# Attention with a mixture of experts: one wait for two scores, and one wait for a step's products

## What was changed

A score with an even number in its step now waits for the bank of the score after it, and a score with an odd number does not wait for a bank. The products wait for the exponentials of their step at side 0, or where a group opens, and no longer at side 1.

```diff
             def scores(s, j):
+
                 u, kt = s // T, s % T
                 n = J * s + j
-                score_bank_free("score", n)
+                if j % 2 == 0:
+                    score_bank_free("score", n + 1)
                 g, half = u // 2, u % 2
...
                 cols = slice(0, HQ) if opens else slice(side * (HQ // 2), (side + 1) * (HQ // 2))
-                pe.wait_ge(exp_done, J * (q + 1))
+                if side == 0 or opens:
+                    pe.wait_ge(exp_done, J * (q + 1))
                 if opens:
```

## What the kernel has to compute

```python
q, k, v = (shp(q), shp(k), shp(v))          # (4, 16, 1024, 8)
attn = softmax(einsum('bhsd,bhtd->bhst', q, k), axis=-1)
ctx = einsum('bhst,bhtd->bhsd', attn, v)
...
x = x + attn_branch(layernorm(x)) + expert_branch(layernorm(x))
```

## Baseline

| | |
|---|---|
| median of 3 runs | 1342.07 us (1341.71 to 1347.55) |
| the profiled execution's own time | 1343.88 us |
| span of the profile | 1342.1 us |
| TensorE matmul busy | 1281.3 us (95%) |
| VectorE busy | 1243.2 us (93%) |
| ScalarE busy | 1172.4 us (87%) |
| row maxima on VectorE (L1134), 1024 of them | 1178.2 us busy, 44.7 us idle before them |
| exponentials on ScalarE (L678), 2048 of them | 1097.6 us busy, 101.2 us idle before them |
| chain that ended last | PE 79%, DVE 15%, issue 3%, ACT 1%, DMA 1% |

### Profiler output for the unedited kernel

One profiled execution on the slowest core, in us unless ns is written; L12 is line 12 of the kernel. 1 busy time (PEld: TensorE's weight loads), 2 busy tenths in 40 slices (PEclk: granted clock), 3 DMA queues, 4 the chain that ended last, 5 costly groups with the idle time before them and its releaser, 6 DMA issues.

```text
span 1342.1 us, 31375 instructions
## 1 busy us (share of the span) xinstructions
PE 1281.3 (95%) x12608; PEld 379.4 (28%) x12608; DVE 1243.2 (93%) x1304; ACT 1172.4 (87%) x2223; POOL 244.7 (18%) x371
## 2 busy tenths in 40 slices
PE   2799999999999999999999999999999999999997
PEld 1222222332222322232222232233222232222223
DVE  6899999999999999999999999999999999999980
ACT  3179998989999899899999989898999989999996
POOL 4052004204301003301321100320430100000010
PEclk8599999999999999999999999999999999999999
DMA  6333223333223233223243222333322333222100
GB/s 174 67 84 80 45 53 68 79 61 77 71 52 62 55 63 71 74 53 61 63 86 61 63 56 50 67 81 61 76 71 53 62 56 61 62 61 63 28 4 17
DMA packets 70805, 85.57 MB, mean 64 GB/s; under 512 B 23844, under 2 KB 42148, under 8 KB 70660
## 3 DMA queue, kind: packets, MB, share of 16 engines
q1 hardware_dynamic: 64960, 69.38, 25.0%
q0 software_dynamic: 4016, 12.98, 3.3%
q10 hardware_dynamic: 1684, 1.20, 0.3%
HBM read 66.21 MB, written 14.68 MB: 60 GB/s over the span
## 4 chain that ended last, share of the span: by engine, by line
PE 79%; DVE 15%; issue 3%; DMA 1%; ACT 1%; POOL 1%; SPq 0%; POOLq 0%; ACTq 0%; DVEq 0%
PE psum L863 36%; PE psum L843 22%; PE psum L828 15%; DVE neg_max L1134 13%; PE psum L738 2%; PE psum L872 1%; PE psum L743 1%; PE psum L768 1%; DMA x_all<-in_x 1%; PE psum L788 1%; ACT p_exp L678 1%; DMA max_q<-q_parts 0%; PE psum L774 0%; DVE bn_st L948 0%; DVE ug L1074 0%
## 5 line engine op out<-in xcount | busy, mean ns | idle before, releaser
L1134 DVE TENSOR_REDUCE neg_max<-psum 128x1 f32<-128x1024 f32 x1024 | 1178.2, 1218 | 44.7 <-PE psum L828 40.5
L678 ACT ACTIVATE p_exp<-psum 128x512 f32<-128x512 f32 x2048 | 1097.6, 598 | 101.2 <-PE psum L843 56.4
L863 PE MATMUL psum<-p_exp,v_now 128*32 128x256 f32 (+1 forms) x7936 | 648.1, 398 | 5.8 <-issue 4.0
L828 PE MATMUL psum<-max_k,max_q 48*128 48x512 bf16 x2048 | 409.3, 384 | 25.9 <-DVE neg_max L1134 18.4
L843 PE MATMUL psum<-exp_q,exp_k 50*128 50x512 bf16 x2048 | 420.0, 387 | 3.2 <-ACT p_exp L678 2.8
L863 PEld LDWEIGHTS psum<-p_exp,v_now 128*32 128x32 f32 x7936 | 156.5, 108 | 389.8 <-ACT p_exp L678 337.0
L843 PEld LDWEIGHTS psum<-exp_q,exp_k 50*128 50x128 bf16 x2048 | 111.0, 92 | 438.3 <-ACT p_exp L678 369.8
L828 PEld LDWEIGHTS psum<-max_k,max_q 48*128 48x128 bf16 x2048 | 103.1, 94 | 62.2 <-DVE neg_max L1134 42.2
L521 POOL CAST max_rows<-neg_max 128x16 bf16<-128x16 f32 x64 | 12.7, 199 | 480.4 <-DVE neg_max L1134 480.4
L529 POOL TENSOR_TENSOR ctx_all<-heads_sb,sum_inv 128x128 f32<-128x128 f32 x64 | 25.6, 423 | 225.2 <-DVE sum_inv L1141 225.1
L461 POOL COPY v_now<-v_all 128x256 f32<-128x256 f32 x32 | 12.8, 400 | 273.4 <-PE psum L863 273.4
(11 more groups left out here) (102 smaller groups left out, 352.6 us busy)
## 6 DMA issues: line engine op xcount, KB each, us to landing
max_q<-q_parts SPq DMA_DIRECT2D x62, 192.0 KB
max_q<-q_parts SPq DMA_DIRECT2D x62, 128.0 KB
max_k<-k_parts SPq DMA_DIRECT2D x64, 96.0 KB
exp_q<-q_parts SPq DMA_DIRECT2D x64, 96.0 KB
exp_k<-k_parts SPq DMA_DIRECT2D x64, 96.0 KB
max_k<-k_parts SPq DMA_DIRECT2D x64, 64.0 KB
max_q<-q_parts SPq DMA_DIRECT2D x64, 64.0 KB
exp_q<-q_parts SPq DMA_DIRECT2D x64, 64.0 KB
```

The source lines that it names most:

```text
L678: nc.scalar.activation(p_exp[:, s % 2, j, :], score_bank("score", J * s + j), ACT.Exp, scale=SCALE).then_inc(exp_done, 1)
L828: mm = nc.tensor.matmul(dst[:, c * HQ:(c + 1) * HQ], max_q[64 * c:64 * c + KR, mg % 2, 2 * p + h, q0:q0 + 128], max_k[64 * c:64 * c + KR, ...
L863: last = nc.tensor.matmul(pv_bank[32 * j:32 * j + 32, cols], v_rows, p_exp[:, q % 2, j, cols], start=opens, stop=(half == 1 and t == T - 1 ...
L1134: nc.vector.tensor_reduce(neg_max[:, mu % 2, col:col + 1], max_slot("max", n), AX.X, ALU.max, negate=True).then_inc(ring_free, 1)
```

## Timing with the edit

About level: a run takes 0.21% more time than it did.

The changed kernel takes 1346.41 us (median of 22 runs, 1345.19 to 1351.06) where the kernel before, timed beside it, takes 1343.29 us (22 runs): a ratio of 1.0021, 95% interval 1.0013 to 1.0028. That is 3.1 us slower, where 6 us faster had been forecast. The profiled execution took 1345.65 us, with a span of 1343.8 us.

The account below looks back on a forecast made before the run. TensorE was taken to set the pace, VectorE's maxima next; fewer score waits would save 10 to 15 us, the products' wait nothing, and with VectorE taking part back 6 of the 10 counted: 1336 us, 8 in 10 between 1319 and 1347.

Parts of the forecast that it names:

- What bounds the kernel: 100 to 1290 us: TensorE, busy 1174.8 of 1190 us, sets the pace; VectorE's maxima have 43 us of idle time behind it.
- the price of a wait: Scores' second half step: the second score starts some 0.02 us late; one common wait gains 10 to 15 us over 512 steps.
- The products' wait: Wait ahead of the second half of the products: shows no gap of its own, counted as nothing.
- VectorE takes a part back: VectorE's two maxima need 2.3 us per step, about a quiet step's length; 6 us of the 10 counted.
- The shared wait: Pair of scores waits for the later bank; where ScalarE is late both start later, costing TensorE next to nothing.
- The way to the other side: If 0.02 us truly waits for ScalarE's exponential, nothing saved; early score missed, 0.1 us at some 100 places: about 1352 us.

## Looking back

### Why the prediction was wrong

A step has four scores (matmuls, issued as pairs 0 and 1, 2 and 3), whose exponentials ScalarE computes. Three PSUM banks hold the scores in turn, so score 3 has to wait until exponential 0 has emptied its bank. A quiet step is one without other work, under 2.26 us.

**What bounds the kernel.** The forecast took TensorE as the pace-setter because it is busy 1174.8 of 1190 us. That hid a chain between two engines: score 0 lands, exponential 0 runs 0.60 us, and only then may score 3 take over its bank. In a quiet step score 0 to score 3 takes 1.135 us by this path, while TensorE's own work up to the second pair needs 1.109 us. A matmul held back by 0.025 us while its neighbour still streams leaves no idle time in the profile, so the engine looks full.

**The step that failed: the price of a wait.** The forecast held that all the waits taken out are normally fulfilled early. It saw the second score of a pair start 0.02 us behind the first, took that for the cost of issuing a second wait, and multiplied it by 512 steps to 10 us, of which 6 were to arrive. It was a true wait for ScalarE: in 394 of 512 steps the second score starts 0.054 to 0.056 us after the end of the exponential whose bank it takes. The pair of scores at the head of the same step also had two waits and started 0.003 us apart; that comparison, in the same trace, spoke against the forecast. The Trainium skill, in "TensorE: Matmul & The Clock Gate", section "Why this matters for your kernels", states that matmuls of 32 rows in distinct row groups start at most 4 ns apart; the 3 to 4 ns of the first pair, of 50 rows each, agree. With the exponential cut by 64 of 512 columns, both waits still in place, the stagger fell to the same 0.003 us and the kernel took 1336.14 us, 0.9952 times before (0.9938 to 0.9965). That this is the 1336 us of the forecast is chance: the shorter exponential ended the true wait and relieved ScalarE as well, while the change removed only the wait's instruction.

**The products' wait.** It was counted as nothing, and that was right: with the products' 480 waits alone taken out the kernel took 1343.38 us beside 1343.37 (ratio 0.999 to 1.0008).

**VectorE takes a part back.** The change saved nothing that VectorE could take back. With the shorter exponential, which did shorten the quiet step by 0.023 us, VectorE's share of the chain rose from 15% to 24%, so the direction was right; how much it took was not separated.

**The shared wait.** The forecast held that waiting for the later bank costs TensorE next to nothing, since the two scores run side by side. In quiet steps this holds: their median went from 2.241 to 2.244 us. Where ScalarE is late it fails, and this is the main cause of the 3.1 us lost. There the early score was ScalarE's next piece of work; held back, it leaves ScalarE without input: in one such step two exponentials that had started 0.477 us apart then started 0.600 us apart. The units in which ScalarE also prepares the next batch grew by 1.52 us in sum and the last two units by 0.97 us, of 3.68 us more between the first score and the last exponential. With the scores' own waits put back in just those 10 of 64 units the kernel took 1343.09 us instead of the changed kernel's 1346.41, 0.9995 times before (0.9986 to 1.0004); with the shared wait alone and the products as before it took 1346.98 us, 1.0029 times before (1.002 to 1.0038).

**The way to the other side.** The forecast named it: a true wait, nothing saved, and the early score missed. Its time, 1352 us from 0.1 us at some 100 places, was too high: in the trace before, one score led its partner by over 0.1 us at only 44 places. The steps of the last two units lost 0.08 us each, those of the units with extra work up to 0.16 us, and most places lost a few ns or nothing. The range (1319 to 1347 us) does contain the time, and the forecast gave 0.46 to a change within 0.5%, but it put the likeliest time on the wrong side.

Left open: the 0.78 us over the 424 other steps are 0.002 us in the median step, which fits the order of the starts (now the first score of the pair starts 0.055 us after the exponential's end and the second 0.003 us behind it), but no run tested that. The 0.41 us of the first unit go with the clock as far as the profiles tell: TensorE was granted its lower level for 6.8 us there instead of 3.4, and of the seven profiles the other one with 3.4 us has 0.03 us more than before, the five with 6.8 us 0.16 to 1.72 us.

### What to carry to other kernels

Before a wait is priced, look for how far behind its releaser the waiting instruction starts: a distance that is the same at most steps is the sign of a true wait. Fewer waits did not remove it here, and a shorter releaser did. A wait that is shared by two pieces of work moves the earlier piece to the later time, which costs nearly nothing while its consumer has other work and a part of the delay where the consumer is hungry (0.08 us of 0.18 in the last two units). The Trainium skill's "Perfetto Trace Analysis", section "Optimization Strategy", says that a gap which repeats on the engine that should be saturated can mean too few buffers. The 0.025 us in each quiet step here, with three banks for four scores, are of that kind, though the profile shows them as a late start beside a running matmul and not as a gap; that a fourth bank would remove them was not run.

### What the hardware showed beside this

A fulfilled wait had no measurable price on TensorE: 480 fewer gave a ratio of 0.999 to 1.0008, which is under 0.003 us each at either end. From the recorded end of an exponential to the start of the score that waits for it passed 0.054 to 0.056 us, in 394 steps of the kernel before. And TensorE's recorded busy time fell by 7.9 us of 1190 while the kernel became slower: where a pair had covered 0.64 us, one score far ahead of the other, it now stood still for 0.28 us and covered 0.39.
